# Row maxima of a non-local block: three rounded products in three row tiles and three banks at a time

**Trace summary.** How to read it: one execution, slowest core, us unless ns; L and a number is a source line. 1 busy time by engine, 2 the same in 40 slices (tenths; PEclk the granted TensorE clock), 3 DMA queues, 4 the chain that set the end, 5 groups by cost and what they waited for, 6 DMA issues and landing times.

```text
span 270.3 us, 8224 instructions; the slowest of 8 cores (265.3 to 270.3 us)
## 1 busy us (share of the span) xinstructions
PE 230.5 (85%) x3302; PEld 137.9 (51%) x3302; DVE 165.8 (61%) x302; ACT 175.2 (65%) x419; POOL 113.5 (42%) x141
## 2 busy tenths in 40 slices
PE   1976889999998966999999979895689999999981
PEld 1443366666554543256666655553167465555330
DVE  2237849888866248425786737605289968788322
ACT  1437567877687768356778847782631877777870
POOL 3224277898595251505999968210000001111111
PEclk9967589999999997559999999997599999999998
DMA  6970000000003300000001310002125610001000
GB/s 140 269 162 5 0 1 2 5 2 2 2 4 76 84 2 2 0 0 2 4 2 40 82 40 4 2 2 51 34 64 126 157 23 14 21 21 22 20 10 19
DMA packets 7477, 10.28 MB, mean 38 GB/s; under 512 B 1904, under 2 KB 4112, under 8 KB 7440
## 3 DMA queue, kind: packets, MB, share of 16 engines
q1 hardware_dynamic: 6992, 8.98, 14.1%
q10 hardware_dynamic: 448, 0.79, 1.1%
HBM read 2.80 MB, written 0.52 MB: 12 GB/s over the span
## 4 chain that ended last, share of the span: by engine, by line
PE 38%; issue 8%; POOL 5%; DVE 4%; ACT 3%; POOLq 0%; DVEq 0%
PE ps L1178 13%; PE ps L1232 6%; POOL kbx L939 4%; PE ps L607 2%; PE ps L587 2%; PE ps L571 2%; PE ps L581 2%; PE ps L1246 1%; PE ps L593 1%; PE ps L613 1%; PE ps L459 1%; PE ps L1215 1%; ACT ex L1359 1%; PE ps L443 1%; PE ps L589 1%
## 5 line engine op out<-in xcount | busy, mean ns | idle before, releaser
L939 POOL TENSOR_TENSOR kbx<-k,cst 64x1024 fp32r<-64x1024 f32 x30 | 62.7, 2089 | 31.0 <-ACT k L722 25.8
L856 DVE TENSOR_REDUCE mneg<-ps 128x8 f32<-128x512 f32 x64 | 42.5, 688 | 25.2 <-PE ps L571 24.5
L1284 DVE TENSOR_REDUCE m<-ps 128x1 f32<-128x512 f32 x64 | 39.9, 676 | 10.6 <-PE ps L1178 10.4
L1178 PE MATMUL ps<-rop,lop 127*128 127x512 f32 (+1 forms) x128 | 41.3, 437 | 1.6 <-ACT ex L1359 0.9
L736 ACT ACTIVATE ex<-ps 128x512 f32<-128x512 f32 x64 | 35.1, 601 | 10.8 <-PE ps L593 9.7
L1359 ACT ACTIVATE ex<-ps 128x512 f32<-128x512 f32 x64 | 34.7, 604 | 5.6 <-PE ps L1178 5.5
L571 PE MATMUL ps<-kbx,qm 128*128 128x512 f32 x64 | 27.6, 479 | 7.8 <-DVE mneg L856 3.4
L1373 POOL TENSOR_TENSOR tmp<-nd,rcp 128x128 f32<-128x128 f32 x7 | 3.2, 460 | 73.7 <-DVE rcp L1300 73.7
L1178 PEld LDWEIGHTS ps<-rop,lop 127*128 127x128 f32 (+1 forms) x128 | 22.3, 192 | 14.7 <-DVE m L1284 4.4
L587 PE MATMUL ps<-bst,keyhot 128*128 128x512 f32 x64 | 29.2, 457 | 0.0
L829 DVE TENSOR_TENSOR qx<-q,cst 128x1024 f32<-128x1024 f32 x14 | 27.3, 1950 | 0.4 <-ACT q L715 0.4
(11 more groups left out here) (134 smaller groups left out, 351.9 us busy)
## 6 DMA issues: line engine op xcount, KB each, us to landing
kbx<-byr SPq DMA_DIRECT2D x4, 256.0 KB, 4.7
kbx<-bmq SPq DMA_DIRECT2D x4, 256.0 KB, 4.3
kbx<-bmq SPq DMA_DIRECT2D x8, 128.0 KB, 2.6
lop<-hi SPq DMA_DIRECT2D x6, 128.0 KB, 2.3
rop<-hi SPq DMA_DIRECT2D x6, 128.0 KB, 2.4
cst<-shape_constants SPq DMA_DIRECT2D x1, 752.0 KB, 11.1
xa<-x_dram ACTq DMA_DIRECT2D x2, 256.0 KB, 6.4
byk<-biases_dram SPq DMA_DIRECT2D x4, 128.0 KB, 9.9
```

Source lines behind the costliest of these rows:

```text
L856: nc.vector.tensor_reduce(mneg[:, b, NH * t:NH * t + NH], ps[:, 2 + at % 2, :].rearrange("p (h m) -> p h m", h=NH), AX_X, ALU.max, negate= ...
L939: nc.gpsimd.tensor_tensor(pairs(kbx, b, a)[r], k32[r, b].unsqueeze(2).broadcast_to([64, 2, NH, WTOK]), head8[r].unsqueeze(1).unsqueeze(3). ...
L1178: return nc.tensor.matmul(out, lhs[:, i, nb * P:(nb + 1) * P], rhs[:, i, h * HALF:(h + 1) * HALF], start=True, stop=True)
L1284: nc.vector.tensor_reduce(m16[:, i % 2, nb, half:half + 1], ps[:, m % 3, :], AX_X, ALU.max).then_inc(n_red, 1)
```

**Starting point.**

| | us |
|---|---|
| median of 3 runs | 270.55 (270.06 to 270.81) |
| profiled execution, its own time | 272.08 |
| its span, slowest core | 270.3 (cores 265.3 to 270.3) |
| PE / DVE / ACT busy over the span | 230.5 / 165.8 / 175.2 |
| products of line 1178, first and last start | 193.9 and 261.7 |
| exponentials of line 1359, first and last start | 209.2 and 262.2 |
| granted PE clock, 190 to 194 us, and from 198 us to 250 us | 0.50, and 1.00 |

**Reference program.**

```python
xf = x.reshape(b, c, n)                       # c = 32, n = 1024
g_x = jnp.einsum('bcn,oc->bno', xf, Wg) + bg
theta = xf.transpose(0, 2, 1)
f = jnp.einsum('bnc,bcm->bnm', theta, xf)     # 1024 x 1024 scores
f_div_C = jax.nn.softmax(f, axis=-1)
y = jnp.einsum('bnm,bmo->bno', f_div_C, g_x)
W_y = jnp.einsum('oi,bihw->bohw', Wz, y) + bz[None, :, None, None]
return W_y + x
```

**Modification.** The row maxima are computed from the rounded tokens alone: 32 rows in place of 127. From step 4 on, in every third step, three such products are issued together: the first from rows 0 to 31, the second from rows 32 to 63, the third from rows 64 to 95, into the three banks. The group waits until all maxima before it are reduced, and DVE is signalled once, behind the third. The first four products, issued ahead, stay as they were, and so do the products for the exponentials.

```diff
--- before.py
+++ after.py
@@ -1194,11 +1194,23 @@
                 if m in (AHEAD, BLOCKS):
                     for signal in n_first:
                         pe.wait_ge(signal, 1 + m // BLOCKS)
-                after(pe, n_red, m - 2)
-                scores(ps[:, m % 3, :], lop[0:P - 1], rop[0:P - 1], i, *block_and_half(m)).then_inc(n_mx, 1)
 
             def max_scores_ahead(m):
                 max_scores(m)
+                after(pe, n_red, m - 2)
+                scores(ps[:, m % 3, :], lop[0:P - 1], rop[0:P - 1], 0, *block_and_half(m)).then_inc(n_mx, 1)
+
+            def max_scores_grouped(m):
+
+                for t in range(3):
+                    max_scores(m + t)
+                pe.wait_ge(n_red, m)
+                for t in range(3):
+                    r = slice(C * t, C * t + C)
+                    i = (m + t) // (2 * BLOCKS)
+                    lhs, rhs = ((lop, rop), (rop, rop), (lop, lop))[t]
+                    mm = scores(ps[:, (m + t) % 3, :], lhs[r], rhs[r], i, *block_and_half(m + t))
+                mm.then_inc(n_mx, 3)
 
             def max_rows(u):
                 pe.wait_ge(n_m8, u + 1)
@@ -1250,8 +1262,8 @@
             def rest():
                 for step in range(STEPS):
                     e = step - LEAD
-                    if AHEAD <= step < SCORES:
-                        max_scores(step)
+                    if AHEAD <= step < SCORES and (step - AHEAD) % 3 == 0:
+                        max_scores_grouped(step)
                     if AHEAD <= step < LEAD:
                         keep_clock(3, 1)
                     if 0 <= e < SCORES:
```

**Predicted.** PE was taken to bound the kernel before, with DVE close behind. Lead 2.5 us, steady part 2 us and coupling 1.5 us, tail unchanged, were summed to about 6 us slower: 276.5 us, range 271.5 to 283.

**Effect.** Slower: a run takes 5.2% more time than it did.

The changed kernel takes 285.36 us (median of 4 runs; the kernel before 270.31 us beside it), a ratio of 1.0525 with a 95% interval of 1.047 to 1.058: 14 to 15 us slower, where 276.5 us and at most 283 us had been forecast. Runs that were disturbed, one of the four here, are left out of every ratio but not of the medians.

What follows compares the result with a forecast made beforehand.

Steps and rivals of the forecast that it cites:

- A group waits until all three banks have been reduced, and the two engines alternate: Every group: DVE, signalled after the third product, makes three reductions, 1.88 us, then has no bank for 0.6 us.
- The lead takes four groups of 2.5 us, 10 us, in place of 7.5: Lead of the non-local stage: four groups replace twelve steps of about 0.63 us, ending about 2.5 us later.
- The steady part costs 2 us more, and 1.5 us for the coupling: Steady part: 16 gaps, less 2 us of reciprocals, give 43 against 41 us; late products for ACT's exponentials add 1.5 us.
- The tail is unchanged: After the last row maximum: the change was claimed to add no time.
- Three products in three row tiles should cost little more than one, so about 10 us of PE time go: PE's products for the maxima: up to two in three of 60 were claimed to go, about 10 us of PE time.
- the favourable rival: Steady part: products overlap fully, reciprocals and copies fill the gap, ACT's 0.78 us a step paces; near 268 us, faster 0.13.
- If the more idle PE loses its clock at the lead it is worse, hence the upper bound: Lead: a more idle PE might lose its clock; no term in the sum, only the upper bound of 283 us.

**Why the prediction was wrong.**

The prediction had the direction and a good part of the mechanism, and was short by more than half of the loss: it put the change at 6 us, and the median moved by 15 us. In the stage from the fourth maximum to the last, which went from 49.9 to 63.6 us, the 13.7 us divide like this: 5.5 us are PE's clock (63.6 us against 58.1 us on a core that kept the clock at 1.00 with added products of constants); 8.2 us are there at full clock, and 4.2 of these go with DVE's share of the work (with the clock held, halving the maxima's input took the stage from 58.1 to 51.2 us, 6.9 us, and the same halving in the kernel before from 49.9 to 47.2, 2.7 us). The last 4.0 us stay with DVE halved and the clock held. Another 1.1 us lie behind the last maximum. In each of these executions the cores whose clocks agree have the same length of this stage within 0.3 us, but the 58.1 us are from one core, and the added products of constants cost some time of their own, so the split is good to one or two microseconds.

The main cause of the measured outcome: three products that wait for all three banks make PE and DVE take turns, 0.53 us of PE and then 1.90 us of DVE, where before each worked on its own bank at the same time; DVE's idle time in the steady part rose from 6.3 to 14.3 us. In the lead, where PE had little else to do, its clock then fell: 0.50 from 201.4 to 221.9 us, after four microseconds with 1.75 us of PE work. That the grouping does it is shown by the kernel with the groups kept and the full products put back: 294.1 us, the same turns, the same fall of the clock. That it is the wait for all three banks is borne out by groups of two, which leave DVE a bank to read: on the one core that kept its clock DVE idled 7.4 us, and the stage took 54.0 us in place of 58.1. How much a clock can cost is shown by the same program on its seven other cores, which were at half clock for 34 us: 67.3 us.

Step by step, the forecast's words in short in italics:

- *A group waits until all three banks have been reduced, and the two engines alternate*: right. The gap that DVE has in a turn was put at 0.6 us; it was 0.6 to 0.7 us at full clock and 0.9 to 1.0 us at half. That DVE is signalled once, behind the third product, is no cost: the three run side by side.
- *The lead takes four groups of 2.5 us, 10 us, in place of 7.5*: it took 12.5 us from the first group's start to the fifth's; with the clock held, 10.7 us. The term was nearly right for full clock.
- *The steady part costs 2 us more, and 1.5 us for the coupling*: undersized at full clock. From the seventeenth maximum to the end of the last it was 46.0 us with the clock held, against 41.5 us before, 4.5 us in place of 3.5. The forecast let 2 us of DVE's reciprocals fall into its gaps. In the trace they often do the opposite: PE's small products, ACT's copy, DVE's reciprocal and the last maximum of a group form one chain, and PE waits at its end, so that groups start up to 4.0 us apart where a bare turn is 2.6 us. ACT's idle time went from 4.7 to 15.4 us. From the fourth maximum to the seventeenth it was 12.1 us against 8.4, 3.7 us in place of 2.5. Together the forecast's 6 us became 8.2 us.
- *The tail is unchanged*: from the end of the last maximum to the end of the span it was 19.3 us on every core before and 20.4 us after. The last group of maxima is issued two steps earlier than the last single one was, so more of the exponentials' work is left behind it.
- *Three products in three row tiles should cost little more than one, so about 10 us of PE time go*: this failed. The three do cost one, but one among full products costs a crossing on either side: 0.43 us to the group and 0.43 us from it, where full products follow at 0.26. A group thus takes 0.43 + 0.43 - 0.26 = 0.60 us of PE in place of 0.78 us for three full ones, and 20 groups free 3.6 us, not 10. With single 32-row products between the full ones, which cross at every product, the kernel took 332.8 us. The step did little harm to the sum, which put no gain on it, but it was the ground of the favourable rival (268 us), which had far less to gain than it assumed. Its 0.78 us a step for ACT doesn't follow from the rows either: 25.6 us of exponentials and 8 us of copies over 48 steps are 0.70 us.
- *If the more idle PE loses its clock at the lead it is worse, hence the upper bound*: this is the step that put the time outside the range. It was a footnote and should have been a term of the sum: the first turn of the lead left PE idle for 1.2 us, and in the kernel before the clock had already been at 0.50 from 186.4 to 196.6 us, behind four microseconds in which PE was busy for 2.41 us. The clock was worth 5.5 us; by an estimate from that figure the change would have taken about 280 us without it, inside the range. The window of the kernel before (length, busy us of PE, its weight loads, DVE, ACT and POOL, PE's granted clock, DMA share, GB/s):

```profile
182.40:186.40 4.00, 2.41 (x98) 1.59 (x90) 2.96 (x10) 1.18 (x3) 0.33 (x1) 1.00 0.08 20
```

The Trainium skill, page "TensorEngine Tiling (Array Packing)", section "Performance Considerations", warns that tiling speeds TensorE up but not the emptying of PSUM, the memory of the banks. The trace agrees: DVE took 0.63 us for a block before and after, and with one wait for all three banks that time moved onto the path.

What stays open: of the 4.0 us that are left with DVE halved and the clock held, 3.2 us lie in the lead (9.9 us from the fourth maximum to the seventeenth, against 6.7 us in the kernel before with the same halving). The added products of constants stand in that stretch too, and PE is busy without a pause for most of it, so a part of the 4.0, by an estimate one to two microseconds, is theirs; the rest may still be the halved turn. The crossings alone can't be the loss, as a group of three with its two crossings takes less of PE than three full products, and full products in the groups made the kernel slower (294.1 us). No run of a kernel with groups held the clock on all cores without adding work to PE. And whether the clock fell by PE's idle time or by the 32-row products can't be told apart inside the changed kernel, as either alone, in another kernel, had it at half.

**What to carry to other kernels.**

When all buffers between two engines are filled in one go behind one wait, they are no longer buffers: price the turn (one side's time plus the other's plus the hand-overs) against the pace before, and take it for every group. Look also for other work of both engines that falls between the fills of one group, as here the reciprocals. Products of another tile shape don't come for their own time among full ones: count two crossings for each group of them. And wherever a change opens waits on PE, put the half-speed clock into the sum as a term, with the length of the stretch until PE is solidly busy again.

**What the runs showed of the hardware.**

- A 512-column product in a 32-row tile and a full product in turn are 0.42 us apart at full clock and 0.72 us at half, against 0.26 us between full ones at full clock. Three products in three row tiles started within 0.01 us of each other and cost the time of one.
- The granted clock can be at half with PE shown busy without a pause: 43.00 of 43.00 us at 0.50 where 32-row products stood singly between full ones, 33.00 of 33.00 us with groups of two. In the kernel before, PE was busy 51.27 of 52.00 us with 1.00. So the busy time that is shown doesn't say by itself which clock is granted.
- The same program can keep the clock on one core and lose it on another of the same execution: with groups of two, core 6 had 1.00 through the stage and took 54.0 us, and the seven others had 0.50 for 34.1 us and took 67.3 us.
